# Where the Hadamard transform of W_down is done: VectorE during the first FFN, or GpSimd during the int8 attention

## The chip, the cores and the metric

One Trainium2 chip, one of its cores. The metric is device time in microseconds (us) for one execution of the whole kernel. A core has TensorE (matrix products, written to PSUM), VectorE, ScalarE and GpSimd (elementwise work), and SyncE, whose queue (SP) starts DMA transfers between HBM and the on-chip SBUF. The engines run their own instruction streams and wait for each other on semaphores.

## The reference

A two-layer perceiver block over x of 8 x 64 x 512 (512 tokens of width 512), in float32. Each layer adds three parts to x, each on a layernorm of x:

```python
x = x + _L0_xattn_ref(_layernorm(x), ctx_2048, itok, ...)   # attention over a context window
x = x + _L0_attn_ref(_layernorm(x), ...)                    # differential attention, 16 heads
x = x + _L0_ffn_ref(_layernorm(x), ...)                     # ternary weights, gate/up 512 -> 2048
x = x + _L1_xattn_ref(_layernorm(x), ctx_2048, ...)         # a decayed summary of the context
x = x + _L1_attn_ref(_layernorm(x), ...)                    # int8 weights and tokens, rotary, causal
x = x + _L1_ffn_ref(_layernorm(x), ...)                     # two Walsh-Hadamard transforms
```

The part that matters here is the last one. Its hidden width is 2048:

```python
x = fwht(x * SU_ug) / SCALE
x_up = x @ W_up.T * (Wscale_ug[:INTER] * SCALE)
x_gate = x @ W_gate.T * (Wscale_ug[INTER:] * SCALE)
x = jax.nn.silu(x_gate) * x_up
x = fwht(x * SU_dp) / SCALE
x = x @ W_down.T * (Wscale_dp * SCALE)
```

The transform of length 2048 may be applied to the rows of W_down (512 x 2048) instead of to x. 2048 is 16 x 128: the kernel does the part across the 16 blocks of 128 columns with additions and subtractions, and the part within a block on TensorE with a 128x128 matrix.

## The kernel before

All five engines walk through six stages in the same order: window attention, differential attention (`diff`), the first FFN (`ffn0`, class `TernaryFFN`), the summary attention (`summary`), the int8 attention (`heads`, class `Int8Attention`) and the second FFN (`ffn1`, class `HadamardFFN`). Between two stages each engine waits until x is complete (`after_diff`, `after_ffn0`, ...). The order within an engine is written out by hand; P is 128, M = 4 blocks of 128 tokens, C = 4 blocks of 128 model columns, F0 = 2048, FT = 16 blocks of 128 hidden columns.

**W_down.** `DownHadamard` (L1679) does the part of the transform across blocks on VectorE, in `ffn0`. W_down has C = 4 row blocks e of 128 x 2048. Each takes four levels n, and each level an addition (L1710) and a subtraction (L1712, L1715) of 128 x 1024 elements, from one buffer to another and back: 32 operations in all, called steps. SyncE loads a block, VectorE transforms it, SyncE stores it to a scratch tensor in HBM (`w_down_turned`). `DownWeights.sync` (L2163) loads all four transformed blocks back into SBUF before the heads begin their work, once `raw_all` is free. `ffn1` then copies pieces of them on GpSimd (L2243), TensorE transposes them and multiplies by the 128x128 matrix.

**ffn0.** TensorE computes gate and up for the 16 hidden blocks (L1837, 16 products each for gate and up); ScalarE applies silu (L1779) and a square (L1784), VectorE multiplies (L1806), GpSimd adds the squares (L1760). VectorE's loop over f is unrolled, and after each L1806 it runs one or two steps of the transform: 24 of the 32. Behind the loop come `cy.vector` (a small chain for the context summary) and the last eight steps. Then `Int8Weights.vector` quantises the weights of the int8 attention: a reduction (L1466), L1468, L1470, ten L1511, one L1513, one L1515, ten L1518. In the meantime the down product runs: for every f ScalarE makes a high part (L1793), GpSimd the low part (L1768, 128x512, both inputs in SBUF), TensorE eight products (L1849). Two buffers carry f and f+1.

**heads.** VectorE: layernorm, L1466 to L1470 for the token scales, then four each of L1982, L1985 and L1988 (`tensor_scalar` of 128x512 from and to SBUF), which quantise the tokens; the projections' output (L1993, from PSUM) and head sums (L2071); L2009 normalises; the rotary part for each m, L2016 (`ta`) and L2023 and L2025 (two each), which need the products `tb` from GpSimd (L1932, two per m). TensorE transposes q and k (L2104) for all four m and then computes scores (L2116). For each m VectorE runs `scores` (L2033 twice from PSUM, L2035, L2037), `outputs` (L2046, L2049 from PSUM, L1466, L1468, L1470, L2053, L2055, L2057) and `add_out` (L2076 from PSUM, L2078), in the order outputs(m-1), scores(m+1), add_out(m-1). TensorE also transposes the weights (L2131) and multiplies by v (L2149); L2149 of the next m waits for add_out. GpSimd has two memsets at the start, eight L1932, and nothing more until `ffn1`.

**Small helper.** `Chain` counts every instruction called through `ch(...)` on a semaphore of its engine; `ch.wait()` waits for all of them so far.

Of the kernel before, what the change touches and what calls it, by code (L numbers as in the profile page):

```python
# [20 lines left out]
P = 128  # L21
# [76 lines left out]
class Core:  # L98


    def __init__(self, nc, ctx, dram):
# [26 lines left out]
        self.tokens_quantised = self.sem("ia_xq_ok")  # L128
# [1550 lines left out]
class DownHadamard:  # L1679


    def __init__(self, core, iw):
        self.c = core
        self.dram = core.nc.dram_tensor("w_down_turned", (D, F0), F32).ap()
        late = iw.wT[:, :, :].rearrange("p c n -> p (c n)").bitcast(F32)[:, 0:F0]
        halves = [core.raw_all[:, n * F0:(n + 1) * F0] for n in range(2)]
        self.src, self.other = [late, halves[1], late, halves[1]], halves[0]
        self.w_in, self.done, self.stored = core.sem("dh_w_in"), core.sem("dh_done"), core.sem("dh_stored")

    def load(self, sp, e):  # L1690
        if e >= 2:
            sp.wait_ge(self.stored, 16 * (e - 1))
        sp.dma_start(self.src[e], self.c.dram["L1_ffn_W_down"][e * P:(e + 1) * P, :]).then_inc(self.w_in, 16)

    def store(self, sp, e):
        sp.wait_ge(self.done, e + 1)
        sp.dma_start(self.dram[e * P:(e + 1) * P, :], self.src[e]).then_inc(self.stored, 16)

    def vector(self, dve, ch, step):

        v, e, n = self.c.nc.vector, step // 8, step % 8 // 2
        sides = (self.src[e], self.other)
        src, dst = (sides[(n + k) % 2].rearrange("p (n a s) -> p n a s", a=2, s=P << n) for k in range(2))
        if step % 2 == 0:
            if n == 0:
                dve.wait_ge(self.w_in, 16 * (e + 1))
                if e:
                    dve.wait_ge(self.done, e)
            ch.wait()
            ch(v.tensor_tensor(dst[:, :, 0, :], src[:, :, 0, :], src[:, :, 1, :], ALU.add))  # L1710
        elif n < 3:
            ch(v.tensor_tensor(dst[:, :, 1, :], src[:, :, 0, :], src[:, :, 1, :], ALU.subtract))  # L1712
        else:
            ch.wait()
            v.tensor_tensor(dst[:, :, 1, :], src[:, :, 0, :], src[:, :, 1, :], ALU.subtract).then_inc(self.done, 1)  # L1715


class TernaryFFN:
# [5 lines left out]
    def __init__(self, core, scope, weights, sums):  # L1724
# [16 lines left out]
        self.down = DownHadamard(core, self.iw)  # L1741
# [56 lines left out]
    def vector(self, dve, ch):  # L1798
# [3 lines left out]
        dve.wait_ge(self.cy.wt_done, 2 * C)  # L1802
        for f in range(FT):
            dve.wait_ge(self.e_ok, f + 1)
            dve.wait_ge(self.u_done, f + 1)
            v.tensor_tensor(self.h[:, f, :], self.e[f % 2][:, :], c.bank[:, 2 * (f % 2) + 1, :], ALU.mult).then_inc(self.h_ok, 1)  # L1806
            for step in range(3 * f // 2, 3 * (f + 1) // 2):
                self.down.vector(dve, ch, step)
        self.cy.vector(dve)
        for step in range(3 * FT // 2, 2 * FT):  # L1810
            self.down.vector(dve, ch, step)
        dve.wait_ge(self.down.done, C)
# [45 lines left out]
class Int8Attention:  # L1858
# [11 lines left out]
    def __init__(self, core, scope, weights):  # L1870
# [3 lines left out]
        def sb(name, shape, dt=F32, s=scope):  # L1874
# [29 lines left out]
            core.sem("ia_tab_in"), core.sem("ia_set"), core.tokens_quantised, core.sem("ia_xt_done"), core.sem("ia_xt_out"), core.sem("ia_qkv_done"))  # L1904
# [15 lines left out]
    def gpsimd(self, pool):  # L1920

        nc, NB, W = self.c.nc, self.NH + self.KVH, self.W
        nc.gpsimd.memset(self.a[:, :, :], 0.0).then_inc(self.set, 1)
        nc.gpsimd.memset(self.v[:, :, :, W:], 1.0).then_inc(self.set, 1)
        pool.wait_ge(self.tab_in, 48)
        for m in range(M):
            pool.wait_ge(self.kq_norm, m + 1)
# [676 lines left out]
```

## Time and profile before

| | before |
|---|---|
| median of 3 runs | 1383.4 us |
| runs | 1375.57, 1383.4, 1387.94 us |
| profiled execution | 1375.57 us |
| its span, first to last instruction | 1373.7 us |
| TensorE, VectorE busy | 1112.0, 769.2 us |
| ScalarE, GpSimd busy | 469.3, 407.1 us |
| TensorE clock granted, mean | 0.818 |

All times in the trace are counted from the span's start. "Busy" is the time in which an engine had an instruction of its own under way. A granted clock of 1 is 2.4 GHz, of 0.5 is 1.2 GHz. In the trace PE is TensorE, PEld its weight load, DVE VectorE, ACT ScalarE, POOL GpSimd, SPq the queue of SyncE. In a row of the timeline the first number is the start, the second the duration, "x4" says that four instructions are merged into the row, and the square bracket tells how long the engine was idle before and who ended it. A duration of VectorE or GpSimd includes the time in which the instruction had been issued and could not yet go ahead. The profiled execution is one of the three runs.

### The profile page before, as it was taken

The numbers are of one execution on the slowest core, as the hardware profiler recorded it, in microseconds if no ns is written. First come the engines' busy times: TensorE is split into PE (matmuls) and PEld (weight loads), VectorE is DVE, ScalarE is ACT, GpSimd is POOL, SyncE is SP. The second block draws the span as 40 slices with busy tenths as digits, with TensorE's granted clock in tenths as the row PEclk, the third lists the DMA queues.
The fourth block names the chain that finished last, engine by engine and source line by source line (L and its number), as shares of the span: only waits on it lengthen the run. The fifth ranks groups of instructions, "written<-read, shape, count | busy, mean of one in ns | idle before, by whom it ended". The sixth has DMA issues, their size and how long they took to land.

```text
span 1373.7 us, 14381 instructions
## 1 busy us (share of the span) xinstructions
PE 1112.0 (81%) x5111; PEld 822.9 (60%) x5111; DVE 769.2 (56%) x1057; ACT 469.3 (34%) x719; POOL 407.1 (30%) x299
## 2 busy tenths in 40 slices
PE   3899977878999896768786878889873597599996
PEld 3544344546777684667575767654442586478885
DVE  6211222663344553898998996658897654533333
ACT  2112222552111453544564453143332222233331
POOL 5230312321000243366466644013540300012211
PEclk9899995995555697888888888989986555699998
DMA  5576700120000022332313210023303000211110
GB/s 170 214 252 232 274 4 18 57 73 24 0 0 1 27 66 93 123 114 86 102 67 118 82 62 16 27 97 122 138 16 124 1 1 0 64 46 61 46 46 31
DMA packets 51601, 106.27 MB, mean 77 GB/s; under 512 B 6924, under 2 KB 26692, under 8 KB 47966
## 3 DMA queue, kind: packets, MB, share of 16 engines
q1 hardware_dynamic: 48350, 94.98, 20.6%
q0 software_dynamic: 3200, 10.62, 2.3%
q8 instruction: 32, 0.52, 0.2%
q14 instruction: 19, 0.16, 0.0%
HBM read 100.33 MB, written 5.24 MB: 77 GB/s over the span
## 4 chain that ended last, share of the span: by engine, by line
PE 59%; DVE 20%; issue 11%; ACT 5%; POOL 2%; DMA 1%; SPq 1%; POOLq 0%; DVEq 0%; ACTq 0%
PE banks L41 7%; PE banks L43 6%; PE banks L42 6%; PE banks L355 6%; PE banks L1837 4%; PE banks L1098 3%; PE banks L1097 3%; PE banks L2149 2%; PE banks L1425 2%; PE banks L1453 2%; PE banks L1849 1%; PE banks L1088 1%; PE banks L1010 1%; PE banks L2116 1%; POOL w_low L1768 1%
## 5 line engine op out<-in xcount | busy, mean ns | idle before, releaser
L156 POOL TENSOR_TENSOR w_low<-w_raw,w_high 128x1024 fp32r<-128x1024 f32 (+2 forms) x66 | 131.3, 2004 | 310.8 <-ACT w_high L152 310.7
L355 PE MATMUL banks<-cs_rows,cs_col 128*2 128x512 f32 x192 | 85.0, 592 | 0.0
L152 ACT CAST w_high<-w_raw 128x1024 fp32r<-128x1024 f32 (+2 forms) x66 | 53.4, 831 | 84.0 <-DMA w_raw<-in_L_attn_Wq 47.3
L1643 POOL TENSOR_TENSOR tw_abs<-tw_abs,tw_w 128x2048 bf16<-128x2048 bf16 x12 | 49.0, 4082 | 85.7 <-DVE tw_abs L1636 85.7
L2237 POOL TENSOR_TENSOR hf_hl<-hf_h,hf_hh 128x512 fp32r<-128x512 f32 x16 | 20.7, 1292 | 154.9 <-ACT hf_hh L2291 154.9
L1425 PE MATMUL banks<-da_k,da_q 64*128 64x128 f32 x256 | 35.0, 392 | 37.9 <-issue 37.9
L41 PE MATMUL banks<-da_xT_high,w_high 128*128 128x512 f32 x128 | 52.4, 409 | 6.7 <-POOL w_low L156 5.7
L1425 PEld LDWEIGHTS banks<-da_k,da_q 64*128 64x128 f32 x256 | 33.3, 285 | 40.9 <-issue 40.9
L930 DVE SCALAR_TENSOR_TENSOR wa_s<-banks,wa_bd 128x288 f32<-128x288 f32 x16 | 7.3, 459 | 86.3 <-PE banks L1098 86.3
L41 PE MATMUL banks<-hf_xhh,w_high 128*128 128x512 f32 x128 | 51.6, 403 | 0.0
L42 PE MATMUL banks<-da_xT_low,w_high 128*128 128x512 f32 x128 | 50.9, 397 | 0.0
L43 PE MATMUL banks<-da_xT_high,w_low 128*128 128x512 f32 x128 | 50.9, 397 | 0.0
L1631 DVE TENSOR_TENSOR tw_abs<-tw_abs,tw_thr 128x2048 bf16<-128x2048 bf16 x12 | 50.3, 4192 | 0.4
L43 PE MATMUL banks<-hf_xhh,w_low 128*128 128x512 f32 x128 | 50.5, 394 | 0.0
L42 PE MATMUL banks<-hf_xhl,w_high 128*128 128x512 f32 x128 | 50.1, 391 | 0.0
L355 PEld LDWEIGHTS banks<-cs_rows,cs_col 128*2 128x2 f32 x192 | 15.0, 84 | 58.5 <-issue 58.5
L1647 POOL TENSOR_TENSOR tw_q<-tw_w,tw_abs 128x2048 bf16<-128x2048 bf16 x12 | 49.2, 4102 | 1.3 <-POOL tw_abs L1643 0.7
L1837 PE MATMUL banks<-ff_xT_high,tw_guT 128*128 128x512 f16 x128 | 48.5, 379 | 0.0
L1837 PE MATMUL banks<-ff_xT_low,tw_guT 128*128 128x512 f16 x128 | 48.5, 379 | 0.0
L1097 PE MATMUL banks<-wa_kvcT,wa_qa 128*128 128x72 f32 x128 | 42.4, 435 | 5.2 <-ACT wa_qr L750 5.2
L670 POOL TENSOR_TENSOR wa_kr<-wa_kr,wa_tab 128x288 f32<-128x288 f32 x8 | 6.4, 794 | 130.5 <-ACT wa_kr L725 130.2
L654 POOL DMA_INDIRECT wa_win<-in_ctx,wa_idx x36 | 38.9, 1080 | 20.2 <-issue 9.9
(419 smaller groups left out, 3089.2 us busy)
## 6 DMA issues: line engine op xcount, KB each, us to landing
cs_rows<-in_ctx SPq DMA_DIRECT2D x16, 1536.0 KB
tw_raw<-in_L_ffn_w_gate_up SPq DMA_DIRECT2D x32, 256.0 KB, 3.7
w_raw<-in_L_xattn_W_o SPq DMA_DIRECT2D x8, 512.0 KB, 23.7
w_raw<-in_L_attn_Wq SPq DMA_DIRECT2D x8, 512.0 KB
w_raw<-in_L_attn_Wk SPq DMA_DIRECT2D x8, 512.0 KB, 48.1
w_raw<-in_L_attn_Wv SPq DMA_DIRECT2D x8, 512.0 KB
w_raw<-in_L_attn_Wo SPq DMA_DIRECT2D x8, 512.0 KB
tw_raw<-in_L_ffn_w_proj SPq DMA_DIRECT2D x16, 256.0 KB, 3.6
```

The lines of the kernel that those rows point to most:

```text
L41: nc.tensor.matmul(out, a[0], b[0], start=start, stop=False)
L42: nc.tensor.matmul(out, a[0], b[1], start=False, stop=False)
L43: return nc.tensor.matmul(out, a[1], b[0], start=False, stop=stop)
L152: self.nc.scalar.copy(self.wh[k][:, 0:cols], self.raw[k][:, 0:cols]).then_inc(self.split_hi[k], 1)
L156: self.nc.gpsimd.tensor_tensor(self.wl[k][:, 0:cols], self.raw[k][:, 0:cols], self.wh[k][:, 0:cols].bitcast(F32), ALU.subtract).then_inc(s ...
L355: ins = nc.tensor.matmul(out, self.col[:, h * self.HALF + r, :], self.rows[h][:, r, :], start=(h == 0 and r == 0), stop=False)
L1097: nc.tensor.matmul(out, self.qa[:, 8 * g:8 * g + 8, :].rearrange("p t h -> p (t h)"), keys(self.kvcT, g), start=True, stop=False)
L1425: ins = nc.tensor.matmul(c.bank[:, 2 + 2 * h + half, cols], self.q[rows, h, cols], self.k[rows, h, cols], start=True, stop=True)
L1631: ch(v.tensor_tensor(by(a), by(a), wide(self.thr[:, :]), ALU.is_gt))
L1643: g.tensor_tensor(a, a, self.w[j][:, :], ALU.subtract).then_inc(self.d_ok, 1)
L1647: g.tensor_tensor(self.q[j][:, :], self.w[j][:, :], a, ALU.add).then_inc(self.q_ok, 1)
L1837: ins = nc.tensor.matmul(c.bank[:, 2 * k + n, :], w.guT[:, j, bass.ds(i * 2 * P + k * P + n * F0, P)], part[:, j, :], start=(j == 0 and pa ...
```

## The change

The transform across blocks moves from VectorE in `ffn0` to GpSimd in `heads`. `DownHadamard` goes, with its scratch tensor, its stores and its loads, and ScalarE's wait for the stores. `DownWeights` loads W_down itself at the place where it loaded the transformed blocks, has a semaphore for each block and one more buffer (`dw_other`), and gets the method `gpsimd`, the same 32 operations in four blocks of eight. GpSimd runs block 0 behind its two memsets, before the rotary products L1932, and blocks 1 to 3 behind them. `ffn1`'s copies on GpSimd wait for all four blocks. VectorE's unrolled loop in `ffn0` becomes a hardware loop of eight rounds with two L1806 each.

```diff
-class DownHadamard:
...
-    def load(self, sp, e):
-        if e >= 2:
-            sp.wait_ge(self.stored, 16 * (e - 1))
-        sp.dma_start(self.src[e], self.c.dram["L1_ffn_W_down"][e * P:(e + 1) * P, :]).then_inc(self.w_in, 16)
...
@@ class TernaryFFN, vector
-        dve.wait_ge(self.cy.wt_done, 2 * C)
-        for f in range(FT):
-            dve.wait_ge(self.e_ok, f + 1)
-            dve.wait_ge(self.u_done, f + 1)
-            v.tensor_tensor(self.h[:, f, :], self.e[f % 2][:, :], c.bank[:, 2 * (f % 2) + 1, :], ALU.mult).then_inc(self.h_ok, 1)
-            for step in range(3 * f // 2, 3 * (f + 1) // 2):
-                self.down.vector(dve, ch, step)
+        def round_(i):
+            for k in range(2):
+                h = self.h[:, bass.ds(i * 2 + k, 1), :].rearrange("p a n -> p (a n)")
+                dve.wait_ge(self.e_ok, 2 * i + k + 1)
+                dve.wait_ge(self.u_done, 2 * i + k + 1)
+                v.tensor_tensor(h, self.e[k][:, :], c.bank[:, 2 * k + 1, :], ALU.mult).then_inc(self.h_ok, 1)
+        with dve.Fori(0, FT // 2) as i:
+            round_(i)
         self.cy.vector(dve)
-        for step in range(3 * FT // 2, 2 * FT):
-            self.down.vector(dve, ch, step)
-        dve.wait_ge(self.down.done, C)
         self.iw.vector(dve, ch)
@@ class Int8Attention
-    def gpsimd(self, pool):
+    def gpsimd(self, pool, ch, down):
...
         nc.gpsimd.memset(self.v[:, :, :, W:], 1.0).then_inc(self.set, 1)
+        down.gpsimd(pool, ch, 0)
         pool.wait_ge(self.tab_in, 48)
         for m in range(M):
...
+        for e in range(1, C):
+            down.gpsimd(pool, ch, e)
@@ class DownWeights
+        self.other = sb("other", [P, F0])[:, :]
+        self.w_in = [core.sem(f"dw_w_in{e}") for e in range(C)]
+        self.bf = core.sem("dw_bf")
 
     def sync(self, sp):
-        sp.wait_ge(self.turned.stored, 16 * C)
         for e in range(C):
-            sp.dma_start(self.w[e], self.turned.dram[e * P:(e + 1) * P, :]).then_inc(self.w_in, 16)
+            sp.dma_start(self.w[e], self.c.dram["L1_ffn_W_down"][e * P:(e + 1) * P, :]).then_inc(self.w_in[e], 16)
+
+    def gpsimd(self, pool, ch, e):
+
+        g = self.c.nc.gpsimd
+        pool.wait_ge(self.w_in[e], 16)
+        if e:
+            pool.wait_ge(self.bf, e)
+        for n in range(4):
+            sides = (self.w[e], self.other)
+            src, dst = (sides[(n + k) % 2].rearrange("p (n a s) -> p n a s", a=2, s=P << n) for k in range(2))
+            if n:
+                ch.wait()
+            ch(g.tensor_tensor(dst[:, :, 0, :], src[:, :, 0, :], src[:, :, 1, :], ALU.add))
+            if n == 3:
+                ch.wait()
+            ins = g.tensor_tensor(dst[:, :, 1, :], src[:, :, 0, :], src[:, :, 1, :], ALU.subtract)
+            ins.then_inc(self.bf, 1) if n == 3 else ch(ins)
@@ class HadamardFFN, gpsimd
-        pool.wait_ge(self.dw.w_in, 16 * C)
+        pool.wait_ge(self.dw.bf, C)
@@ build, sync
-                turned = ffn0.down
-                turned.load(sp, 0)
                 ffn0.cy.sync(sp)
-                sp.wait_ge(ffn0.cy.wt_done, 2 * C)
-                turned.load(sp, 1)
-                for e in range(2):
-                    turned.store(sp, e)
-                    turned.load(sp, e + 2)
                 sp.wait_ge(ffn0.u_done, FT)
                 weights1.sync(sp)
-                for e in range(2, C):
-                    turned.store(sp, e)
@@ build, scalar
-                act.wait_ge(ffn0.down.stored, 16 * C)
                 weights1.scalar(act)
```

## Rows read from the trace of the kernel before

**Rows 1.** The page, part 4: shares of the chain that ended last.

```profile
PE 59%; DVE 20%; issue 11%; ACT 5%; POOL 2%; DMA 1%; SPq 1%; POOLq 0%; DVEq 0%; ACTq 0%
```

**Rows 2.** Busy times by stretch (start:end, length, engines, clock, DMA), the heads.

```profile
core 0: us, PE busy (x) PEld busy (x) DVE busy (x) ACT busy (x) POOL busy (x), PEclk, DMA share, GB/s
1037.00:1170.00 133.00, 85.97 (x432) 72.78 (x432) 76.40 (x132) 31.62 (x47) 12.38 (x12) 0.57 0.08 32
```

**Rows 3.** Chain by time (first row) and timeline of VectorE, gate and up.

```profile
907.14 55.25 PE banks L1837 x256
...
914.15 0.69 DVE L1806 TENSOR_TENSOR ff_h<-ff_e,banks 128x512 f32<-128x512 f32 x1 [1.60 <-PE banks L1837]
```

**Rows 4.** Timeline of GpSimd and VectorE, attention stages: together and each alone.

```profile
85.98 0.79 POOL L670 TENSOR_TENSOR wa_kr<-wa_kr,wa_tab 128x288 f32<-128x288 f32 x1 [40.38 <-ACT wa_kr L725]
...
536.13 9.36 POOL L156 TENSOR_TENSOR w_low<-w_raw,w_high 128x1024 fp32r<-128x1024 f32 x4 [12.28 <-ACT w_high L152]
...
738.12 8.11 POOL L156 TENSOR_TENSOR w_low<-w_raw,w_high 128x1024 fp32r<-128x1024 f32 x3
...
742.47 1.40 DVE L1350 TENSOR_SCALAR da_r<-da_r,da_lam 128x4 f32<-128x4 f32 x1
743.91 2.87 DVE L1352 TENSOR_TENSOR da_s<-da_s,da_r 128x512 f32<-128x512 f32 x1
...
871.56 0.23 DVE L1350 TENSOR_SCALAR da_r<-da_r,da_lam 128x4 f32<-128x4 f32 x1
871.82 0.69 DVE L1352 TENSOR_TENSOR da_s<-da_s,da_r 128x512 f32<-128x512 f32 x1
```

**Rows 5.** Chain by time (first row) and timeline of GpSimd, down product.

```profile
978.36 2.16 POOL w_low L1768
...
983.48 1.50 POOL L1768 TENSOR_TENSOR w_low<-ff_h,w_high 128x512 fp32r<-128x512 f32 x1 [0.74 <-ACT w_high L1793]
...
990.15 1.30 POOL L1768 TENSOR_TENSOR w_low<-ff_h,w_high 128x512 fp32r<-128x512 f32 x1 [0.70 <-ACT w_high L1793]
...
1003.37 6.87 POOL L1768 TENSOR_TENSOR w_low<-ff_h,w_high 128x512 fp32r<-128x512 f32 x2 [0.75 <-ACT w_high L1793]
```

**Rows 6.** Timeline of VectorE and GpSimd: weight quantisation and summary attention.

```profile
988.33 5.49 DVE L1466 TENSOR_REDUCE iw_scale<-tw_late_rows 128x10 f32<-128x5120 f32 x1
...
1021.43 5.36 POOL L452 TENSOR_TENSOR x_res<-x_res,sa_gamma_beta 128x512 f32<-128x512 f32 x4 [11.19 <-DMA sa_gamma_beta<-in_L_xattn_beta]
...
1023.12 2.47 DVE L466 TENSOR_TENSOR sa_xn<-sa_xn,banks 128x512 f32<-128x512 f32 x4
```

**Rows 7.** DMA issues (us to landing), one stretch, and timelines, first half of heads.

```profile
w_raw<-w_down_turned SPq DMA_DIRECT2D x2, 1024.0 KB, 6.3
...
1038.09 0.85 SPq L2166 DMA_DIRECT2D w_raw<-w_down_turned  x2
...
1044.00:1046.00 2.00, 0.00 (x0) 0.00 (x0) 1.90 (x6) 0.00 (x0) 0.00 (x0) 0.50 1.02 430
...
1044.65 0.17 DVE L1468 TENSOR_SCALAR ia_a_scale<-ia_a_scale 128x4 f32<-128x4 f32 x1
...
1045.07 1.67 DVE L1982 TENSOR_SCALAR ia_xn<-ia_xn,ia_a_scale 128x512 f32<-128x512 f32 x4
...
1048.24 1.43 DVE L1988 TENSOR_SCALAR ia_xq<-ia_xn 128x512 bf16<-128x512 f32 x4
...
1065.55 5.54 POOL L1932 TENSOR_TENSOR ia_tb<-ia_qkv,ia_rope 128x320 f32<-128x320 f32 x4 [26.93 <-DVE ia_qkv L2009]
...
1076.09 2.47 POOL L1932 TENSOR_TENSOR ia_tb<-ia_qkv,ia_rope 128x320 f32<-128x320 f32 x2 [1.10 <-DVE ia_rot L2025]
...
1081.42 0.42 DVE L2025 TENSOR_TENSOR ia_rot<-ia_ta,ia_tb 128x256 f32<-128x256 f32 x1
```

**Rows 8.** Timeline of VectorE, scores(2) and add_out(0), and of GpSimd, FFN1.

```profile
1113.03 2.48 DVE L2033 TENSOR_TENSOR ia_s<-banks,ia_mask 64x1024 f32<-64x1024 f32 x2 [1.44 <-PE banks L2116]
...
1118.92 0.75 DVE L2076 SCALAR_TENSOR_TENSOR ia_t<-banks,ia_y_scale,iw_scale_rows 128x512 f32<-128x512 f32 x1 [0.90 <-PE banks L2140]
...
1169.71 0.53 POOL L2243 COPY hf_down<-w_raw 128x128 f32<-128x128 f32 x2 [91.16 <-DVE x_res L2078]
```

More of the change, by code:

```diff
@@ L1676, in out @@
             ins.then_inc(self.t_out, 1)
-class DownHadamard:
[L1682 to L1688, printed above, removed]
-    def load(self, sp, e):
-        if e >= 2:
-            sp.wait_ge(self.stored, 16 * (e - 1))
-        sp.dma_start(self.src[e], self.c.dram["L1_ffn_W_down"][e * P:(e + 1) * P, :]).then_inc(self.w_in, 16)
[L1695 to L1715, printed above, removed]
 class TernaryFFN:
@@ L1740, in __init__ @@
         self.iw = Int8Weights(core, *weights.late, scope)
-        self.down = DownHadamard(core, self.iw)
         self.g_done, self.u_done, self.e_ok, self.h_ok, self.sq_ok, self.acc_ok = (
@@ L1903, in __init__ @@
         self.tab_in, self.set, self.xq_ok, self.xt_done, self.xt_out, self.qkv_done = (
-            core.sem("ia_tab_in"), core.sem("ia_set"), core.tokens_quantised, core.sem("ia_xt_done"), core.sem("ia_xt_out"), core.sem("ia_qkv_done"))
+            core.sem("ia_tab_in"), core.sem("ia_set"), core.sem("ia_xq_ok"), core.sem("ia_xt_done"), core.sem("ia_xt_out"), core.sem("ia_qkv_done"))
         self.qkv_ok, self.sq_ok, self.var, self.std, self.kq_norm, self.ta_ok = (
@@ L2153, with __init__ @@
 class DownWeights:
-    def __init__(self, core, scope, turned):
-        self.c, self.turned = core, turned
+    def __init__(self, core, scope):
+        self.c = core
         sb = lambda name, shape: scope.enter_context(core.nc.sbuf_tensor("dw_" + name, shape, F32))
         self.w = [core.raw_all[:, 0:F0], core.raw_all[:, F0:2 * F0], sb("w2", [P, F0])[:, :], sb("w3", [P, F0])[:, :]]
-        self.w_in = core.sem("dw_w_in")
+        self.other = sb("other", [P, F0])[:, :]
+        self.w_in = [core.sem(f"dw_w_in{e}") for e in range(C)]
+        self.bf = core.sem("dw_bf")
     def sync(self, sp):
-        sp.wait_ge(self.turned.stored, 16 * C)
         for e in range(C):
-            sp.dma_start(self.w[e], self.turned.dram[e * P:(e + 1) * P, :]).then_inc(self.w_in, 16)
+            sp.dma_start(self.w[e], self.c.dram["L1_ffn_W_down"][e * P:(e + 1) * P, :]).then_inc(self.w_in[e], 16)
[14 more added lines that the diff above has]
+            ins.then_inc(self.bf, 1) if n == 3 else ch(ins)
 class HadamardFFN:
@@ L2461, in build @@
             heads = Int8Attention(core, scope, weights1)
-            down = DownWeights(core, scope, ffn0.down)
+            down = DownWeights(core, scope)
         with ExitStack() as scope:
@@ L2520, in _ @@
                 after_summary(pool)
-                heads.gpsimd(pool)
+                heads.gpsimd(pool, ch, down)
                 after_heads(pool)
```

1 line of the change is left out of this document (removed).

## The prediction

> **What bounds the kernel now.** I read four views, in this order. The page first: of the chain that ended last TensorE holds 59%, VectorE 20%, GpSimd 2% [rows 1]. A share of the whole span can't price work that moves from one stage to another, so next the busy times by stretch: in the head attention stage, to which the work goes, VectorE is busy 76.40 us of 133, GpSimd 12.38, TensorE's granted clock 0.57 [rows 2]. Third, the chain by time. In gate and up, the stretch from which most of the work is taken, it is one piece of 256 TensorE products, 216 ns each, with nothing between [rows 3]. In the down product behind it, it goes round TensorE, ScalarE and GpSimd (L1768); in the heads it runs mostly over VectorE until 1081.84 us. Last, the instructions of VectorE and GpSimd in order of time, side by side, to see whether these two can work at once.
>
> **What the trace says of the two together.** A GpSimd subtract of 128x1024 with both inputs in SBUF takes 2.34 us (9.36 for four) with VectorE quiet. From 738.12 three of them take 8.11 instead of 7.02, and meanwhile VectorE's L1350, a tensor_scalar over 4 columns that takes 0.23 alone, takes 1.40, and behind it L1352, a tensor_tensor that takes 0.69 alone, takes 2.87 [rows 4]. So such a VectorE instruction stands until the running GpSimd operation is over (2.2 us in the second case), and the next GpSimd operation stands until VectorE's is over: they alternate. Not every VectorE instruction is caught. L466, a tensor_tensor with one input in PSUM, took 0.62 each under L452 on GpSimd, and under the reduction of 5.49 GpSimd kept its 1.30 [rows 5, 6]. Caught are tensor_tensor with two SBUF inputs, and tensor_scalar from SBUF. That line matters: were every VectorE instruction caught, reductions and PSUM readers too, the last two terms below, 1.1 and 5.9, would be about 3.5 and 13, the sum 9 higher. I go by [rows 5, 6].
>
> The Trainium skill (SBUF — State Buffer, section Who interferes with whom) draws the line at the same place: the second pair of ports is an exclusive lock for a whole instruction, wanted by GpSimd, by VectorE instructions with two SBUF inputs and by VectorE's two-port modes, while other VectorE instructions don't meet it. By that rule the sum stays as it is, and it speaks against this change.
>
> **What is removed.** 32 VectorE operations, four stores, four loads. 24 of the 32 lie under gate and up, where TensorE never waits: the 55.25 us are all products, and VectorE still idles before L1806 (1.60 us in one round) [rows 3]. Worth 0; the hardware loop put there is paid from that idle time too. ScalarE's removed wait for the stores is worth 0: what it copies next is made by the quantisation that begins at 988.33, when the last store has just been issued. Eight operations lie in the down product and end by 988.3, and the round there waits for L1768. Alone L1768 takes 1.30 us; under these the second one took 2.16, and those of the next two rounds 1.50 each [rows 5]. Without them 0.86 + 2 x 0.2 come back. The quantisation (L1466 to L1518) slides 14.8 us forward but keeps its own collisions (6.87 for two L1768, instead of 2.60), still inside the stage. Sum: **-1.3 us**. Bounds: 0, and -5.9 if all that L1768 took above 1.30 in the six rounds came back (0.86 + 4 x 0.2 + 4.27).
>
> **What is added.** 32 GpSimd operations of 128x1024: 32 x 2.34 = 74.9 us, in four blocks of eight. Nearest in form is the subtract of [rows 4]; adding and striding are new. A strided 128x288 multiply took 0.79, 2.74 ns a column with its start-up in it, against 2.29 for the subtract, so 2.34 to 2.8 us; I take the subtract's, which has the same size and type. GpSimd's own time is hidden in the heads; what counts is whom it stops.
>
> *Block 0* waits for its load. The two w_raw loads land after 6.3 us on average; at 420 to 430 GB/s a megabyte takes 2.5, so the first lands 5.2 after 1038.09: at 1043.3 [rows 7]. The rows loaded now are as large, so this stays. VectorE is then at L1466 (free), and next come L1468 and 12 tensor_scalars (L1982, L1985, L1988), 1044.65 to 1049.67, all on the chain, all caught [rows 7]. Eight GpSimd operations alternate with the first eight of these: 1043.4 + 8 x 2.34 + 1.8 (what VectorE holds in between) + 0.2 (gaps) = 1064.1; then 0.28 to finish the eighth and 5 x 0.36 for the last five: 1066.2 instead of 1049.67. **+16.5 us.** The rotary products on GpSimd (L1932) are asked for at 1065.55 + 16.5, after the block: unharmed.
>
> *Blocks 1 to 3* start when the last L1932 ends, at 1078.56 [rows 7], their loads long in. VectorE still has seven caught rotary instructions before 1081.84 (two of m=2; L2016, L2023 and L2025 of m=3), and TensorE waits for them. They take turns with seven GpSimd operations: 7 x 2.34 + 2.1 held + 0.4 = 18.9, ending at 1097.5. **+15.6 us.** Then VectorE waits for scores and L2037 is caught once, at half an operation on average: **+1.1.** 17 GpSimd operations are left, 40 us: they reach through outputs(0), scores(2) and add_out(0). There L1468 (half of the time, 0.6), L2053 (1.2), L2055 and L2057 (2.1 each) come to 6.0, of which the 1.44 us that VectorE waits before L2033 pays a part; L2037 adds 1.1, the 0.90 before L2076 is spent, L2078 adds 1.1 [rows 8]: **+5.9.** Then GpSimd is through, some 40 us before FFN1 asks for it (L2243, 1169.71). Bounds for all four blocks: half an operation per caught instruction gives 14 + 8 + 1.1 + 3 = 26; a full one for each, also for the later seven, 16.5 + 15.6 + 2.3 + 12 = 46.
>
> The clock: 0.57 over 133 us means that TensorE had its upper level of 2.4 GHz for about 19 us of them [rows 2]. The longer idle can take some of these spells; I add 0, and for a sixth of them 3 us in the range. The Trainium skill (TensorE: Matmul & The Clock Gate, Part 1) has the array fall to 1.2 GHz after idling; by it those 3 us are real.
>
> Queues: on SP six issues ahead of the down product go, none waited for; the four loads before the heads keep their place. On GpSimd only L1932 stands behind block 0 and FFN1's copies behind blocks 1 to 3; both are asked for after the blocks end.
>
> **Sum:** -1.3 + 16.5 + 15.6 + 1.1 + 5.9 = +37.8 us. The profiled execution took 1375.57 us (span 1373.7), so its like would take 1413.4. It was the fastest of three, 7.8 below their median of 1383.4; against the median the sum is 1421.2, and I predict **1421**.
>
> **Rivals.**
> A. *The work hides* (the other side, not slower). GpSimd idles 27 us before L1932 and 91 us after it [rows 7, 8]; if its operations didn't stop VectorE, the move would cost nothing and give the 1.3 to 5.9 us of the down product: 1378 to 1382 from the median. For it: GpSimd's idle. Against: [rows 4]. It decides if a caught instruction loses under 0.56 us: some 27 lie on the chain, and 27 x 0.56 less 1.3 is the 13.8 us that make 1%.
> B. *Half stops.* VectorE runs several instructions in each gap, and only waits for an operation under way are paid: 26 less 1.3 to 5.9, so 1404 to 1408. For it: no row here has more than two caught instructions in succession. Against: in [rows 4] GpSimd came in between those two.
> C. *More than that.* The strided form is dearer, 3 us instead of 2.34, and the blocks reach outputs(1) too: 17 operations on the chain x 0.66 = +11, 1432, and +6 for outputs(1), 1438. For it: the form is new. Against: the 0.79 above.
> D. *Faster by over 1%.* It needs 13.8 us, and the down product holds 5.9. No place for it.
>
> **How the numbers follow.** My forecast 0.66, B 0.14, C 0.09, A 0.09, D 0.02. Under 1% (13.8 us) a run can't be told from no change. The range leaves out A and D: its low end is B's 1404 less 6 of the 8 us by which runs of one kernel differ, 1398; its high end 1383.4 - 1.3 + 46 + 3 = 1431 with C above it, 1440. Slower by over 1% begins at 1397.2: forecast, B and C make 0.89, less a little for B's edge 0.87. Within 1%: A and that edge, 0.11. Faster 0.02.
>
> **What would show it.** In the profile after: L1837 still one piece of 55 us; L1768 above 1.6 us only under L1513 and L1515; GpSimd operations of 2.3 to 2.8 us in the heads; L1982 to L1988 some 2.7 us apart until about 1065; L1932 never late; seven rotary instructions of 2.3 to 3.1 us; outputs(0) stretched, outputs(1) not; FFN1 unchanged. It would be wrong if the tensor_scalars kept 0.42 us beside GpSimd, if L1932 came late (then the chain runs over GpSimd), or if a GpSimd operation took over 3 us.

## The result and the profile after

| | before | after |
|---|---|---|
| median | 1381.24 us (4 runs, 1375.57 to 1387.94) | 1423.93 us (4 runs, 1415.54 to 1429.88) |
| profiled execution | 1375.57 us | 1418.46 us |
| span | 1373.7 us | 1416.6 us |

The ratio is 1.0276, 95% interval 1.0228 to 1.0325: the change makes the kernel 2.8% slower. It rests on all 23 runs of the kernel after that are on record (median 1417.97 us, 36.7 above before), of which the table has four; their median alone would give 1.031. 1421 was predicted. Behind the removed lines the line numbers are 40 to 43 lower, the last one 20: L1837, L1768, L1982, L1932, L2023 and L2243 are now L1794, L1727, L1942, L1890, L1983 and L2223. The new addition on GpSimd is L2142, the subtraction L2145.

The page of the kernel after: its span, the busy times, and the shares of the chain, which answer to [rows 1].

```profile
span 1416.6 us, 14414 instructions
...
PE 1114.3 (79%) x5107; PEld 825.4 (58%) x5111; DVE 764.6 (54%) x1025; ACT 469.9 (33%) x719; POOL 479.1 (34%) x331
...
PE 58%; DVE 23%; issue 11%; ACT 4%; POOL 2%; SPq 0%; DMA 0%; POOLq 0%; DVEq 0%; ACTq 0%
```

GpSimd has 72 us more and still holds 2% of the chain. VectorE lost 32 operations and its busy time hardly moved (769.2 before): what it lost in work it got back in stops, and its share of the chain rose from 20% to 23%. Somebody who reads only the busy times sees nothing here.

Busy times of the heads after, the stretch that answers to [rows 2]. It is cut at the same points of the work: its start lies 7.65 us before L1467 for the token scales, as 1037.00 lay before L1468, and its end 0.35 us behind the last update of x.

```profile
core 0: us, PE busy (x) PEld busy (x) DVE busy (x) ACT busy (x) POOL busy (x), PEclk, DMA share, GB/s
1044.58:1212.65 168.07, 84.41 (x428) 70.77 (x432) 116.32 (x132) 31.64 (x47) 91.83 (x44) 0.55 0.07 26
```

The stretch is 35.1 us longer, with nearly the same busy time of TensorE and ScalarE; VectorE, with the same 132 instructions, is busy 39.9 us more.

GpSimd's timeline after (start, duration, idle before): block 0, the rotary products, the beginning of block 1, the last operation and FFN1's first copies.

```profile
1051.10 2.34 POOL L2142 TENSOR_TENSOR dw_other<-w_raw 128x1024 f32<-128x1024 f32 x1 [4.91 <-DMA w_raw<-in_L_ffn_W_down]
1053.40 2.34 POOL L2145 TENSOR_TENSOR dw_other<-w_raw 128x1024 f32<-128x1024 f32 x1
1055.82 2.40 POOL L2142 TENSOR_TENSOR w_raw<-dw_other 128x1024 f32<-128x1024 f32 x1
...
1089.36 5.55 POOL L1890 TENSOR_TENSOR ia_tb<-ia_qkv,ia_rope 128x320 f32<-128x320 f32 x4 [18.75 <-DVE ia_qkv L1969]
...
1102.34 2.52 POOL L2142 TENSOR_TENSOR dw_other<-w_raw 128x1024 f32<-128x1024 f32 x1
...
1160.65 3.21 POOL L2145 TENSOR_TENSOR dw_w<-dw_other 128x1024 f32<-128x1024 f32 x1
1212.37 0.53 POOL L2223 COPY hf_down<-w_raw 128x128 f32<-128x128 f32 x2 [48.51 <-DVE x_res L2038]
```

And VectorE's over the same time, which answers to [rows 7, 8]: the token quantisation, the rotary part from the moment at which blocks 1 to 3 start, one L1997, outputs(0), and for comparison the first tensor_scalar of outputs(1), when GpSimd is quiet.

```profile
1052.23 1.24 DVE L1467 TENSOR_SCALAR ia_a_scale<-ia_a_scale 128x4 f32<-128x4 f32 x1
...
1053.72 9.74 DVE L1942 TENSOR_SCALAR ia_xn<-ia_xn,ia_a_scale 128x512 f32<-128x512 f32 x4
1063.49 7.74 DVE L1945 TENSOR_SCALAR ia_xn<-ia_xn 128x512 f32<-128x512 f32 x4
1071.27 1.43 DVE L1948 TENSOR_SCALAR ia_xq<-ia_xn 128x512 bf16<-128x512 f32 x4
...
1102.58 2.56 DVE L1983 TENSOR_TENSOR ia_rot<-ia_ta,ia_tb 128x256 f32<-128x256 f32 x1
1105.06 2.56 DVE L1985 TENSOR_TENSOR ia_rot<-ia_ta,ia_tb 128x256 f32<-128x256 f32 x1
1107.65 2.85 DVE L1976 TENSOR_TENSOR ia_ta<-ia_qkv,ia_rope 128x640 f32<-128x640 f32 x1
...
1131.32 1.92 DVE L1997 TENSOR_TENSOR ia_s<-ia_s,ia_mx 128x1024 f32<-128x1024 f32 x1
...
1149.09 0.15 DVE L1467 TENSOR_SCALAR ia_y_scale<-ia_y_scale 128x1 f32<-128x1 f32 x1
...
1149.47 1.47 DVE L2013 TENSOR_SCALAR ia_y<-ia_y,ia_y_scale 128x512 f32<-128x512 f32 x1
1150.98 2.46 DVE L2015 TENSOR_SCALAR ia_y<-ia_y 128x512 f32<-128x512 f32 x1
1153.48 2.46 DVE L2017 TENSOR_SCALAR ia_yq<-ia_y 128x512 bf16<-128x512 f32 x1
...
1173.75 0.49 DVE L2013 TENSOR_SCALAR ia_y<-ia_y,ia_y_scale 128x512 f32<-128x512 f32 x1
```

Lay the two side by side. As long as GpSimd works on block 0, VectorE's tensor_scalars take some 2.4 us each (L1942: 9.74 for four; before, 1.67), one for one with GpSimd's operations. When the block is done, the four L1948 take 1.43, as before. The same alternation comes back in the rotary part.

The stages, each from one mark on VectorE to the next. The marks are the end of `cs_summary`, the start of L1772 (L1815 before) behind the down product, the start of the token scales' L1467, the end of the quantised tokens, the start of L1969, the end of the last L1983/L1985, the end of L1997 of m=0, and the ends of x's first and last update:

| us | before | after | difference | predicted |
|---|---|---|---|---|
| down product | 39.69 | 38.24 | -1.45 | -1.3 |
| summary attention, layernorm | 31.35 | 32.09 | +0.74 | 0 |
| token quantisation (block 0) | 5.02 | 20.47 | +15.45 | +16.5 |
| projections, norms | 14.91 | 15.69 | +0.78 | 0 |
| rotary (blocks 1 to 3) | 17.26 | 32.04 | +14.78 | +15.6 |
| to L2037 / L1997 of m=0 | 12.10 | 12.81 | +0.71 | +1.1 |
| to add_out(0) | 26.46 | 31.17 | +4.71 | +5.9 |
| add_out(1) to (3) | 49.25 | 47.89 | -1.36 | 0 |
| sum | 196.04 | 230.40 | +34.4 | +37.8 |
| FFN1 | 204.05 | 204.30 | +0.25 | 0 |

The spans differ by 42.9 us, of which these rows hold 34.6. The other 8.3 lie ahead of the down product: `cs_summary` ended at 973.61 before and at 981.90 after. The repeats below come back to them.

### The profile page after: what moved, and what is told of

The parts are those of the page before. It is cut to its first block, busy times and chain, and to the rows that moved or that the text cites. A ratio compares the mean times of both kernels' runs of the same rounds, so it can differ in the third digit from the quotient of the medians.

```text
span 1416.6 us, 14414 instructions
## 1 busy us (share of the span) xinstructions
PE 1114.3 (79%) x5107; PEld 825.4 (58%) x5111; DVE 764.6 (54%) x1025; ACT 469.9 (33%) x719; POOL 479.1 (34%) x331
## 4 chain that ended last, share of the span: by engine, by line
PE 58%; DVE 23%; issue 11%; ACT 4%; POOL 2%; SPq 0%; DMA 0%; POOLq 0%; DVEq 0%; ACTq 0%
PE banks L41 7%; PE banks L42 7%; PE banks L43 7%; PE banks L354 6%; PE banks L1794 4%; PE banks L1097 3%; PE banks L1096 3%; PE banks L2109 2%; PE banks L1424 2%; PE banks L1452 2%; DVE da_a L1357 1%; PE banks L1087 1%; PE banks L1806 1%; DVE da_s L1351 1%; DVE da_s L1341 1%
## 5 line engine op out<-in xcount | busy, mean ns | idle before, releaser
L1424 PE MATMUL banks<-da_k,da_q 64*128 64x128 f32 x256 | 35.7, 396 | 38.4 <-issue 38.4
L1646 POOL TENSOR_TENSOR tw_q<-tw_w,tw_abs 128x2048 bf16<-128x2048 bf16 x12 | 49.2, 4102 | 1.3 <-POOL tw_abs L1642 0.7
L1794 PE MATMUL banks<-ff_xT_high,tw_guT 128*128 128x512 f16 x128 | 48.5, 379 | 0.0
L1794 PE MATMUL banks<-ff_xT_low,tw_guT 128*128 128x512 f16 x128 | 48.5, 379 | 0.0
```

Source lines behind the costliest of these rows:

```text
L1424: ins = nc.tensor.matmul(c.bank[:, 2 + 2 * h + half, cols], self.q[rows, h, cols], self.k[rows, h, cols], start=True, stop=True)
L1646: g.tensor_tensor(self.q[j][:, :], self.w[j][:, :], a, ALU.add).then_inc(self.q_ok, 1)
L1794: ins = nc.tensor.matmul(c.bank[:, 2 * k + n, :], w.guT[:, j, bass.ds(i * 2 * P + k * P + n * F0, P)], part[:, j, :], start=(j == 0 and pa ...
```

## The experiments

The theory: GpSimd and VectorE hold something by turns, for a whole instruction; a VectorE tensor_tensor with two SBUF inputs or a tensor_scalar within SBUF waits for the GpSimd instruction under way. The rivals: the loads of W_down from their new source disturb the stage; or GpSimd's time itself, through its queue, is what costs; or something else in the change slows the stages ahead of the first FFN. The table has the stages of each trace, and the ratio to the kernel before from the timed runs. Its column "products" is the sum of five pieces of the chain by time, of 32 TensorE products each (L2116 of m=0 and the four L2149, under the lines of each variant); the work in them is the same in every kernel, and only TensorE's clock changes them. The last but one column is the sum of the stages less that of before, with the products put at before's 32.5: what the stops alone cost.

| | block 0 stage | rotary | to add_out(0) | sum of stages | products | stops | ratio (95%) |
|---|---|---|---|---|---|---|---|
| before | 5.02 | 17.26 | 26.46 | 196.0 | 32.5 | | |
| before again | 5.02 | 17.30 | 26.39 | 196.4 | 32.6 | 0.3 | 1.0024 (0.9979 to 1.0069) |
| after | 20.47 | 32.04 | 31.17 | 230.4 | 30.6 | 36.3 | 1.0276 (1.0228 to 1.0325) |
| after again | 20.39 | 32.08 | 28.61 | 227.1 | 27.8 | 35.7 | 1.0270 (1.0183 to 1.0358) |
| no GpSimd work | 5.03 | 17.30 | 26.46 | 196.1 | 32.5 | 0.1 | 0.9996 (0.9946 to 1.0047) |
| block 0 alone | 20.36 | 17.24 | 26.39 | 211.1 | 32.6 | 15.0 | 1.0167 (1.0086 to 1.0247) |
| halves | 17.05 | 24.54 | 24.20 | 214.9 | 29.8 | 21.6 | 1.0175 (1.0095 to 1.0255) |
| memset | 16.60 | 17.25 | 27.41 | 206.8 | 28.5 | 14.7 | 1.0079 (1.0031 to 1.0126) |
| late | 5.02 | 19.47 | 28.60 | 203.7 | 25.9 | 14.3 | 1.0054 (1.0005 to 1.0103) |
| late, halves | 5.01 | 20.33 | 28.06 | 202.3 | 31.2 | 7.6 | 1.0007 (0.9972 to 1.0042) |

**The 32 operations left out.** All else of the change stays: the removals, the loads, the order of the queues.

```diff
-        down.gpsimd(pool, ch, 0)
...
-        for e in range(1, C):
-            down.gpsimd(pool, ch, e)
...
-        pool.wait_ge(self.dw.bf, C)
+        for e in range(C):
+            pool.wait_ge(self.dw.w_in[e], 16)
```

> The changed kernel with all 32 GpSimd operations of the transform left out (its blocks 0 to 3 do nothing, FFN1 takes W_down untransformed, so the part across blocks of the transform is not computed). Theory T (VectorE and GpSimd take turns at a shared lock): nothing of the cost is left and only the gain in the down product stays, 1.4 us in the trace, so 0 to 3 us below the kernel before, ratio 0.998 to 1.000; the down product from 38.8 to 37.4 us, the heads 133 us as before. Rival R1 (some of the loss comes from what else changed: the hardware loop on VectorE, other buffers, the 8.3 us by which the profile of the changed kernel is late before the first FFN): 5 to 10 us above the kernel before, and the stages ahead of the first FFN late again.

1387.1 us against 1388.04. FFN1 takes W_down untransformed here, so this kernel leaves part of the result out. Every stage of the heads is back within 0.1 us, so there the loads and queues cost nothing. What VectorE no longer does in `ffn0` gives at most the 0.8 us of the down product (38.93), which no timing here can resolve, and in the trace the summary attention takes them back: 32.08 us, as in every variant, against 31.35 and 31.82 in the two traces of the kernel before. The loss in the heads comes from the 32 operations. Of the whole time the interval leaves room for 0.5% that would have another cause.

**Block 0 alone.** Blocks 1 to 3 are left out.

```diff
-        for e in range(1, C):
-            down.gpsimd(pool, ch, e)
```

> The changed kernel with block 0 kept and blocks 1 to 3 left out (three quarters of the transform are not computed). T: block 0 alone costs what it did in the trace, 15.4 us at the token quantisation, and 0.8 for the colder TensorE behind it; so 14 to 16 us above the kernel before, ratio 1.010 to 1.012. Rival R2 (the cost grows with the GpSimd time alone, 18.7 of 74.9 us): a quarter of the whole, 9 us, ratio 1.006.

The token quantisation takes 20.36 us, the rotary part is back at 17.24: 15.3 us of the loss are block 0's, the rest belongs to the others. In time it is 1408.96 against 1388.04. The ratio, 1.0167, lies above the 1.010 to 1.012 that I expected, which its wide interval (four runs) still holds; the rival's 1.006, a cost in proportion to GpSimd's time, lies outside it.

**Every operation in two halves of 512 columns.** The same work, 64 operations; `parts` holds the two halves of target and source, and the subtractions are cut alike.

```diff
-            ch(g.tensor_tensor(dst[:, :, 0, :], src[:, :, 0, :], src[:, :, 1, :], ALU.add))
+            for to, fr in parts:
+                ch(g.tensor_tensor(to[:, :, 0, :], fr[:, :, 0, :], fr[:, :, 1, :], ALU.add))
```

> The changed kernel with each GpSimd operation of the transform cut in two of 128x512 (64 operations of about 1.27 us instead of 32 of 2.34, GpSimd time 81 us instead of 75). T: a caught VectorE instruction waits for one short operation only. Block 0: 13 caught instructions meet 13 of 16 operations, 13 x 1.1 = 14 us late instead of 15.4; rotary part: seven instructions x 1.2 = 8 instead of 14.8, each about 1.4 us instead of 2.5; outputs(0) about 3 instead of 4.7, outputs(1) perhaps 2 more. So 9 to 12 us faster than the changed kernel, ratio to the kernel before 1.018 to 1.022. Rival R2 (a slowdown in proportion to GpSimd's busy time): as slow as the changed kernel or 2 to 3 us slower, ratio 1.028 to 1.033.

GpSimd and VectorE in this kernel, at block 0 and in the rotary part:

```profile
1066.03 2.85 POOL L2154 TENSOR_TENSOR dw_other<-w_raw 128x512 f32<-128x512 f32 x2
...
1068.95 2.72 POOL L2150 TENSOR_TENSOR w_raw<-dw_other 128x512 f32<-128x512 f32 x2
```

```profile
1065.15 5.41 DVE L1942 TENSOR_SCALAR ia_xn<-ia_xn,ia_a_scale 128x512 f32<-128x512 f32 x4
...
1110.81 1.48 DVE L1983 TENSOR_TENSOR ia_rot<-ia_ta,ia_tb 128x256 f32<-128x256 f32 x1
1112.21 1.48 DVE L1985 TENSOR_TENSOR ia_rot<-ia_ta,ia_tb 128x256 f32<-128x256 f32 x1
```

A stopped VectorE instruction now takes 1.4 to 1.5 us instead of 2.4 to 2.6, though GpSimd has as much to do: it waits for one instruction, and the price is that instruction's length times the number of stops. In the rotary part, where VectorE has seven instructions to be stopped, the extra time halves (7.3 instead of 14.8). At block 0 it falls only from 15.5 to 12.0: there all 12 tensor_scalars are stopped now, where whole operations caught seven of them and L1467, so the block's own length begins to decide. The time is 1411.25 us, 11.0 under the 1422.22 of the changed kernel's repeat below. A slowdown in proportion to GpSimd's busy time, the rival, would have made it no faster.

**The kernel after, and the kernel before, once more.**

> The changed kernel again, for a comparison on this chip. T: ratio to the kernel before 1.025 to 1.031, with the same terms in the trace (-1.4 down product, +15.4 block 0, +14.8 rotary, +4.7 outputs(0)). If the 8.3 us before the first FFN are a matter of the single execution, they will be another number here; under R1 they will be 5 to 9 again.

> The kernel before again, for a second profile on this chip. T: from the end of the context summary to the end of the heads 196 us as in the first profile, and what differs between executions lies ahead of it: that point at 973.6 us in the first profile of before, 981 to 992 in the profiles of the changed kernel and its variants, so here anywhere from 973 to 992. Rival R1 (the changed kernel slows the stages ahead of the first FFN): 973 to 976 again.

From the token quantisation to L1997 the stages that GpSimd meets repeat to 0.1 us; to add_out(0) it is 28.61 here and 31.17 in the first trace. The chain by time shows where the difference lies, in TensorE's first 32 products by v (before, after, after again):

```profile
1101.27 6.67 PE banks L2149 x32
```

```profile
1140.56 6.68 PE banks L2109 x32
```

```profile
1139.31 3.70 PE banks L2109 x32
```

and the busy times of that piece, of the kernel after in its first trace and in its second, with the granted clock in the third column from the end:

```profile
1140.50:1147.20 6.70, 6.70 (x34) 6.63 (x32) 3.18 (x2) 2.70 (x3) 6.56 (x3) 0.50 0.01 2
```

```profile
1139.30:1143.00 3.70, 3.70 (x34) 3.63 (x32) 3.25 (x2) 0.97 (x2) 3.56 (x2) 0.93 0.02 4
```

At 1.2 GHz the piece takes 6.68 us; with 2.4 GHz for most of it, 3.70. In the kernel before all five such pieces ran at the lower level or nearly so (5.1 to 7.1 us). In most of the stretched kernels one to three of the five met the upper level, and which ones changes between two executions of one kernel. So a trace of these stages can be judged only after the products are put at one clock, as the table does: 36.3 and 35.7 us of stops, where the plain sums said 34.4 and 31.0. This is good to about 1 us, since the five pieces are not all that the clock touches: from ScalarE's `ia_yT` to the `ia_t` that reads the four products L2100 it is 1.13 us or 1.98, and the first trace has one more of the slow ones than the kernel before. Why the upper level was granted where it was has not been tried.

The difference of the medians is 34.2 us here; in the first comparison it is 42.7 with the four runs of the table and 36.7 with all 23.

The 8.3 us ahead of the down product stay open. By what I had written down, both repeats came out as the rival has it, that something else in the change slows the stages ahead of the first FFN: `cs_summary` ended at 981.06 in the repeat of the kernel after (5 to 9 us late again) and at 973.78 in that of the kernel before. In the variants it ended between 978.7 and 992.1, that without GpSimd work among them (988.2). Against the rival stand two things. In the variant with the starts put off and halves, whose code up to there is the changed kernel's, it ended at 972.82. And by time the variant without the operations shows no loss, though its trace is 14.6 us late there: that execution took 1390.31 us, while the two traced executions of the kernel before, 1375.57 and 1375.99 us, were among the fastest of theirs. So the point moves with the execution; whether the change moves it too isn't shown, and what moves it wasn't pursued.

**Memsets in the operations' place.** Each is a memset of 128x2048 that takes 1.80 us alone; the transform is left out. It writes SBUF and reads nothing. Each memset also waits for the one before it (not in the cut), which the additions and subtractions did only between levels.

```diff
-            ch(g.tensor_tensor(dst[:, :, 0, :], src[:, :, 0, :], src[:, :, 1, :], ALU.add))
+            ch(g.memset(self.other, 0.0))
```

> The changed kernel with each of the 32 GpSimd operations replaced by a memset of 128x2048 (1.80 us in the trace), which writes SBUF and reads nothing; the part across blocks of the transform is not computed. T as worked out from the trace alone (any GpSimd operation stops any caught VectorE instruction): block 0 costs 8 x 1.8 less overlap = 11 to 13 us, the seven rotary instructions 7 x 1.8 = 11 to 12. T in the sharper form (a tensor_scalar from SBUF wants both ports and is stopped by a write; a tensor_tensor with two SBUF inputs wants the shared read port only and isn't): block 0 again 11 to 13, the rotary part 0, and in outputs(0) only L2013, L2015 and L2017 are late. Rival R2 (only the reading and the adding on GpSimd count): both 0.

```profile
1053.80 1.96 POOL L2140 MEMSET dw_other<- 128x2048 f32 x1
```

```profile
1052.15 7.93 DVE L1942 TENSOR_SCALAR ia_xn<-ia_xn,ia_a_scale 128x512 f32<-128x512 f32 x4
...
1099.43 0.43 DVE L1983 TENSOR_TENSOR ia_rot<-ia_ta,ia_tb 128x256 f32<-128x256 f32 x1
...
1109.41 1.23 DVE L1997 TENSOR_TENSOR ia_s<-ia_s,ia_mx 128x1024 f32<-128x1024 f32 x1
...
1127.64 1.99 DVE L2015 TENSOR_SCALAR ia_y<-ia_y 128x512 f32<-128x512 f32 x1
```

The tensor_scalars are stopped for a memset's length, 1.99 us each, and the tensor_tensors aren't stopped at all: 0.43 and 1.23, as when GpSimd is quiet, and the rotary stage is back at 17.25, though memsets run from 1097.52 on and the part ends at 1100.87. Of the two forms of the theory that I had written down, the one from the trace alone (any GpSimd operation stops both, 11 to 12 us in the rotary part) missed, and the sharper one came true. So two kinds of stop are told apart: a tensor_scalar within SBUF is stopped by any GpSimd instruction on SBUF tried here, a tensor_tensor with two SBUF inputs only by one that reads SBUF. The Trainium skill (SBUF — State Buffer, section Who interferes with whom) says the same: the second input of such a tensor_tensor comes over the shared read interface, which a GpSimd instruction that only writes leaves free. A cause like "GpSimd keeps the SBUF busy" would have stopped both.

**The starts put off.** Block 0 waits until the tokens are quantised, blocks 1 to 3 until the rotary part is done.

```diff
+        pool.wait_ge(self.xq_ok, M)
         down.gpsimd(pool, ch, 0)
...
+        pool.wait_ge(self.rot_ok, 2 * M)
         for e in range(1, C):
```

> The changed kernel with both starts put off: block 0 waits until VectorE has quantised the tokens, blocks 1 to 3 until it has done the rotary part. T: block 0 then runs 18.7 us from there beside projections, which read PSUM and aren't caught; it collides only with L1959 to L1969 at its end and holds up L1890 by 3 to 5 us: 5 to 9 us instead of 15.4. The rotary part costs 0 instead of 14.8. Blocks 1 to 3 then last until outputs(1) is over: 0.7 + 4.7 + 3 to 5. In all 14 to 19 us above the kernel before, 14 to 18 below the changed kernel, ratio 1.010 to 1.014. Rival R2 (cost in proportion to GpSimd's time): no change, 1.025.

The same 32 operations at the same length, and of 36 us of stops 14.3 are left; 6.6 of these the clock gives back in this trace, so the sum is 7.7 longer (ratio 1.0054). 5.02 at block 0: nothing there. What remains are new stops: four L1971 (before, L2009) and a gain step ahead of them, and outputs(0) and (1), which blocks 1 to 3 now both meet:

```profile
1072.67 1.34 DVE L1966 SCALAR_TENSOR_TENSOR ia_ss<-ia_ss,ia_gain 128x64 f32<-128x64 f32 x1
1074.05 6.55 DVE L1971 TENSOR_TENSOR ia_qkv<-ia_qkv,ia_ss 128x640 f32<-128x640 f32 x4
...
1142.00 2.66 DVE L2015 TENSOR_SCALAR ia_y<-ia_y,ia_y_scale 128x512 f32<-128x512 f32 x1
1144.69 2.46 DVE L2017 TENSOR_SCALAR ia_y<-ia_y 128x512 f32<-128x512 f32 x1
```

I expected 14 to 19 us, which is what the stops cost; the time missed it (7.5 us, 0.7 to 14.3), since the clock wasn't in the expectation: in this trace it makes 6.6 us of the difference. Three of the five products ran faster here:

```profile
1095.30 2.76 PE banks L2078 x32
...
1111.38 3.85 PE banks L2111 x32
...
1171.36 5.21 PE banks L2111 x32
```

Where VectorE takes turns with TensorE and ScalarE it has two or three stoppable instructions in a row, not twelve: that is what the later start is worth.

**The starts put off, and halves.**

> Both mendings together: the starts put off (block 0 behind the quantised tokens, blocks 1 to 3 behind the rotary part) and every GpSimd operation cut in two of 512 columns. The put-off starts alone took 1396.77 us against 1389.2 for before (ratio 1.0054). Lock theory (a caught VectorE instruction waits for the GpSimd instruction under way, and no longer): what the put-off starts still cost, about 9 us in the trace, lies in the VectorE instructions of the projections' output, the rotary part and outputs(0) and (1), each stopped by up to 2.4 us; with pieces of 1.2 us each loses half, so about 4 to 6 us over before remain: 1391 to 1395, ratio 1.003 to 1.005; not under before's time, since nothing is gained but the 1.3 us of the down product. Rival (the cost of the put-off version is GpSimd arriving late at L1891 and behind, not the stops of VectorE): cutting adds some 0.2 us to each operation and saves nothing, so 1396 to 1402, ratio 1.0055 to 1.009.

1389.1 us against 1388.31, ratio 1.0007: not to be told from the kernel before. The trace has it 6.3 us longer, only 1.4 less than with whole operations; with the products at one clock it is 7.6 against 14.3, so the cut halved the stops, as the theory has it, and the clock hid it. In outputs(0) and (1) the tensor_scalars fell from 2.46 to 1.37; the four L1971 did not (6.79 instead of 6.55), and in the rotary part the first products came late, since block 0, now some 0.15 us longer for each operation (two halves take 2.48 to 2.50 us, a whole one 2.34), reached to 1069.42, behind L1971's start at 1064.71. Against the rival, that cutting saves nothing, stand those tensor_scalars and the halved stops. The time agrees, 1.0007 against the rival's 1.0055 to 1.009; it lies below my 1.003 to 1.005, which its interval still holds in part. No version with the work on GpSimd came out faster than the kernel before.

**The lesson applied to the kernel before.** Its own GpSimd operations stop VectorE too, in the differential attention. There every L156 of 1024 columns is cut in two and each L1643 and L1647 (128x2048, in the quantisation of the ternary weights) in four.

```diff
-        g.tensor_tensor(a, a, self.w[j][:, :], ALU.subtract).then_inc(self.d_ok, 1)
+        for at in range(0, 2048, 512):
+            ins = g.tensor_tensor(a[:, at:at + 512], a[:, at:at + 512], self.w[j][:, at:at + 512], ALU.subtract)
+        ins.then_inc(self.d_ok, 1)
```

> The kernel before with GpSimd's long operations of the attention stages cut: the low part of the weights (128x1024) in two of 512 columns, the two ternary operations (128x2048) in four of 512. Nothing else is changed. T: the same lock works there: VectorE's L1342, L1350, L1352, L1358 and L1631 take 15, 8, 7, 8 and 23 us more in all than alone, 61 us, in a stage where VectorE is busy 92% of the time. With operations of half or a quarter of the length more than half of these waits go, 30 to 40 us, and a third to two thirds of that reaches the end: 10 to 25 us faster than before, ratio 0.982 to 0.993. Rival R3 (these waits are hidden behind other engines): 0.998 to 1.002, as GpSimd gets 0.2 us longer with each cut.

A miss: I expected 0.982 to 0.993, and the ratio is 1.0068, interval 1.0016 to 1.012, slower if anything. Groups by line between 560 and 960 us (busy time, mean ns), the kernel before first, then the cut one:

```profile
L1631 DVE TENSOR_TENSOR tw_abs<-tw_abs,tw_thr 128x2048 bf16<-128x2048 bf16 x12 | 50.3, 4192 | 0.4
...
L1647 POOL TENSOR_TENSOR tw_q<-tw_w,tw_abs 128x2048 bf16<-128x2048 bf16 x12 | 49.2, 4102 | 1.3 <-POOL tw_abs L1643 0.7
L1643 POOL TENSOR_TENSOR tw_abs<-tw_abs,tw_w 128x2048 bf16<-128x2048 bf16 x12 | 49.0, 4082 | 85.7 <-DVE tw_abs L1636 85.7
```

```profile
L1634 DVE TENSOR_TENSOR tw_abs<-tw_abs,tw_thr 128x2048 bf16<-128x2048 bf16 x12 | 29.2, 2432 | 0.4
...
L1653 POOL TENSOR_TENSOR tw_q<-tw_w,tw_abs 128x512 bf16<-128x512 bf16 x48 | 88.5, 1871 | 1.3 <-POOL tw_abs L1647 0.7
```

The page of the cut kernel, shares of the chain:

```profile
PE 55%; DVE 18%; issue 9%; POOL 7%; ACT 6%; DMA 3%; SPq 1%; POOLq 0%; ACTq 0%; DVEq 0%
```

VectorE's L1631 lost 21 us of stops, as the theory has it, and the five lines of the expectation together 30, from 127.2 to 96.9 us; L1633 and L1636, which it didn't name, gained 10. But L1653 on GpSimd takes 88.5 us instead of 49.2, and GpSimd, with 2% of the chain before [rows 1], holds 7%. From this I conclude, without a further run, that cutting gives the turn to the other engine more often, and that it pays only where the engine that is being cut has time to spare.

## Why the prediction was right, and where its terms were off

- **What is removed is worth nothing under gate and up.** Confirmed: L1794 is one piece of 55.25 us in the chain after, as L1837 was.

```profile
915.43 55.25 PE banks L1794 x256
```

- **Down product, -1.3.** -1.45 in the first trace, and -0.8 and -0.8 in the two next ones. L1727 after:

```profile
984.81 1.29 POOL L1727 TENSOR_TENSOR w_low<-ff_h,w_high 128x512 fp32r<-128x512 f32 x1 [8.67 <-ACT w_high L1752]
...
989.05 1.60 POOL L1727 TENSOR_TENSOR w_low<-ff_h,w_high 128x512 fp32r<-128x512 f32 x1 [1.14 <-ACT w_high L1752]
...
998.15 7.45 POOL L1727 TENSOR_TENSOR w_low<-ff_h,w_high 128x512 fp32r<-128x512 f32 x3 [1.41 <-ACT w_high L1752]
```

  The quantisation slid forward with its collisions (7.45 for three, where 3.90 would be undisturbed), as the prediction had it. The variants with halves and memsets show 40.6, 0.9 more than before: from trace to trace this term moves by more than it is worth.
- **Block 0, +16.5: measured 15.4.** The mechanism is as told: eight operations against the first eight stoppable instructions (L1467, four L1942, three L1945), then five that run free. GpSimd started 1.1 us before L1467, 1.25 predicted. The 1.1 too much lie in the turn: the sum has 2.34 for GpSimd and 0.23 for what VectorE holds in between, 2.6 with gaps; from one operation's start to the next it is 2.44 ((1068.21 - 1051.10) / 7). The two overlap in the rows: the four L1942 end at 1063.46, and GpSimd's next operation began at 1063.14 and takes 2.52 us, hardly more than the 2.34 of one alone.
- **Rotary, +15.6: measured 14.8.** Seven instructions, 2.45 to 2.85 us each, as named. The same small excess.
- **L2037, +1.1: 0.7**, and 0.7 in the repeat.
- **outputs(0) to add_out(0), +5.9: measured 4.7**, and 5.1 in the repeat once its fast products are put at 6.68. The stops of L2015 and L2017 are nearly right (2.46 each, 2.0 more than alone, where the sum had 2.1). Too much was L1467, for which the sum had 0.6 and which is not stopped at all in this form (0.15). It ran while a GpSimd operation was under way (1148.32 to 1150.66). The Trainium skill (VectorE: DVE Perf Modes, What auto-detection actually checks) has an instruction with a single source take the two-port mode if source and destination are in SBUF and their outermost non-unit dimensions are both even or equal. Four columns meet that, and the trace agrees: 1.24 us for 128x4. One column leaves no non-unit dimension; that its 0.15 us come from this is my inference, and no run here tests it.
- **outputs(1) not reached, L1932 never late, FFN1 unchanged.** Right: 0.49 for L2013 at 1173.75; L1890 came 18.75 us after block 0; L2223 was asked for 48.5 us after the last block had ended. FFN1 took 204.30 us, though 206.2 in the repeat, which wasn't followed up.
- **The clock, 0, with 3 us of loss in the range.** This step missed in sign. The longer idle took few of the spells of the upper level, if any: 0.55 over 168.07 us is 17 us of them, and the kernel before had 19 by [rows 2], 16 in its second trace. They fell on other work. On the five products 2.0 us came back in the first trace and 4.7 in the repeat; in the first some 0.9 of it went again on L2100. The -1.36 of the row add_out(1) to (3) is mostly that: one L2109 at 4.71 where L2149 had 6.69. Small losses stand against it: +0.78 in the projections, gone in the repeat with 14.77, and +0.74 in the summary attention, which the variant without the operations has too.
- **The rivals.** A (the work hides) is refuted by block 0 alone, B (half stops) by VectorE's rows of 2.4 to 2.9 us, C (3 us an operation) by 2.34 to 2.54 for nearly all; only those that had to wait for VectorE's longer L1976 or L1997 took 2.9 to 3.2.

The total fits better than its parts deserve. The stops cost 36 us with the small rows in it, 37.8 were predicted; the clock gave 2 to 5 back. The traces differ by 34.4 and 31.0 in these stages, the medians by 36.7 (all 23 runs; 42.7 with the table's four) and 34.2. That 1421 lies within 3 us of the table's 1423.93 is in part luck: what the forecast had too much was met by the choice of runs and by the few us ahead of the first FFN whose cause is open.

## What to carry to other kernels

Idle time of GpSimd is no free room: before moving work there, list VectorE's instructions that overlap it, and count those with two SBUF inputs and the tensor_scalars within SBUF; each on the chain costs the length of one GpSimd instruction. Put the work where VectorE reads PSUM, reduces, or waits for TensorE (here that took the stops from 36 to 14 us, and cutting from 14 to 8), and make the GpSimd instructions short if GpSimd has time to spare and VectorE hasn't. In the kernel before, where GpSimd alternates with VectorE in the ternary quantisation, cutting its operations made it no faster. Work taken off an engine that waits anyway wins nothing: the most to be had here was the 1.3 us of the down product, and TensorE's 55 us without a gap said so beforehand.

## What was not expected of the hardware

A GpSimd memset stops a tensor_scalar (1.99 us against 0.43) but not a tensor_tensor with two SBUF inputs (0.43). A tensor_scalar over 4 columns is stopped for 1 us, one over 1 column is not. A scalar_tensor_tensor over 64 columns with two SBUF inputs (L1966) is stopped like a tensor_tensor: 1.34 us instead of 0.22. In the heads it went one instruction a turn on each side, with one exception in the traces of the variants: with the starts put off, L2015 was issued at 1142.00, GpSimd began its next operation at 1142.04 all the same, and L2015 took 2.66 us. And the same 32 TensorE products took 3.70 us in one execution of the kernel after and 6.68 in another.
